# Row offsets stored and loaded in runs and two borders without GpSimd's drain; the gated product in runs of four, its end by bank

## The edit

Row offsets: `st` (128 x 26) is transposed on TensorE, copied by ScalarE to 26 rows of 128, and stored by two DMAs whose runs in HBM are 64 numbers (256 bytes), in place of four DMAs of single numbers. In build they are read as 25 rows of 128 numbers, subtracted as rows, and the degrees are transposed back on TensorE. The blocks of `prepare` and `order_again` end without GpSimd's drain; SyncE then waits in `prepare` for the stores of the offsets. Gated product: `turn_g` and `use` come in runs of four steps; the last 28 uses come bank by bank, and the turning back of a bank stands behind the products of the next.

```diff
-        block = l.block()
+        block = l.block(no_gpsimd_drain=True)          # prepare and order_again
...
-            sp.wait_ge(s["find"], 8)
-            view = st_dram.rearrange("(j a h y) -> a h y j", j=NJ, a=2, h=2)
-            for a in range(2):
-                for h in range(2):
-                    sp.dma_start(view[a, h], st[SLOTS * a:SLOTS * a + SLOTS, h:2 * NJ:2],
-                                 allow_slow_non_contiguous=True).then_inc(k["starts"], 16)
+            sp.wait_ge(s["wht_act"], len(cuts) + 1)
+            view = st_dram.rearrange("(j a h y) -> h j a y", j=NJ, a=2, h=2)
+            for h in range(2):
+                sp.dma_start(view[h], st_rows[h:2 * NJ:2, :].rearrange("j (a y) -> j a y", a=2)).then_inc(k["starts"], 16)
             sp.wait_ge(s["stored"], 32)
+            sp.wait_ge(k["starts"], 32)
...
+            act.wait_ge(s["wht_pe"], len(cuts) + 1)
+            nc.scalar.activation(st_rows, ps[0:2 * NJ, 0, 0:P], ACT.Copy).then_inc(s["wht_act"], 1)
...
+            pe.wait_ge(s["find"], 8)
+            nc.tensor.transpose(ps[0:2 * NJ, 0, 0:P], st[:, :], k["ident"][:]).then_inc(s["wht_pe"], 1)
...
-            sp.dma_start(low_st[:], st_dram[0:NP].rearrange("(c p) -> p c", p=P), allow_slow_non_contiguous=True).then_inc(s["deg"], 16)
-            sp.dma_start(deg[:], st_dram[1:NP + 1].rearrange("(c p) -> p c", p=P), allow_slow_non_contiguous=True).then_inc(s["deg"], 16)
+            sp.dma_start(low_row, st_dram[0:NP].rearrange("(c p) -> c p", p=P)).then_inc(s["deg"], 16)
+            sp.dma_start(high_row, st_dram[1:NP + 1].rearrange("(c p) -> c p", p=P)).then_inc(s["deg"], 16)
...
-                    nc.tensor.transpose(ps[0:1, PR, 0:P], mx[:], k["ident"][:]).then_inc(s["peak"], 1)
+                    nc.tensor.transpose(ps[0:1, PR, 0:NB], mx, k["ident"][0:NB, 0:NB])
+                    nc.tensor.transpose(ps[:, PR, P:P + NB], deg_row, k["ident"][0:NB, 0:NB]).then_inc(s["peak"], 1)
...
-            for q in range(0, len(steps), 2):
-                for after in (q + AHEAD, q + AHEAD + 1):
-                    if after < len(steps):
-                        turn_g(after)
-                for now in (q, q + 1):
-                    if now < len(steps):
-                        use(now)
+            in_turn = len(steps) - AHEAD
+            for q in range(0, in_turn, RUN):
+                for after in range(q + AHEAD, min(q + AHEAD + RUN, len(steps))):
+                    turn_g(after)
+                for now in range(q, min(q + RUN, in_turn)):
+                    use(now)
+            copied(len(steps) - 2)
+            copied(len(steps) - 1)
             for bank in range(4):
-                back(bank)
+                for b in range(NB - AHEAD // NC, NB):
+                    for i in range(2 * bank, min(2 * bank + 2, NC)):
+                        use(b * NC + i)
+                if bank:
+                    back(bank - 1)
+            back(3)
...
-                act.wait_ge(s["used"], len(steps) - NC + min(2 * bank + 2, NC))
+                act.wait_ge(s["used"], len(steps) - AHEAD + AHEAD // NC * min(2 * bank + 2, NC))
```

More of the change, by code:

```diff
@@ L81, in sem, with block @@
         return self.ctx.enter_context(self.nc.semaphore(f"{self.name}_{name}"))
-    def block(self):
-        return self.ctx.enter_context(self.nc.Block())
+    def block(self, **how):
+        return self.ctx.enter_context(self.nc.Block(**how))
 @contextmanager
@@ L183, in prepare @@
         gdiag = l.sb("gdiag", [P, EA, P])
+        st_rows = gdiag[0:2 * NJ, 0, :]
         rdiag = attr[:, 0:7 * 32, :].rearrange("p t a -> p (t a)").rearrange("p (i n) -> p i n", i=7)
@@ L554, in order_again @@
         search = Search(nc, l, k, dst_dram, masks)
-        block = l.block()
+        block = l.block(no_gpsimd_drain=True)
         counted = []
@@ L635, in _ @@
                         pool.wait_ge(s_out[p][h], 16 * HALF * LOOPS)
+                        pool.wait_ge(s_turn[p][h], LOOPS + 1)
                 search.pool(pool)
@@ L646, in _ @@
             with only_if(sp, flag):
-                sp.wait_ge(k["starts"], 64)
+                sp.wait_ge(k["starts"], 32)
                 for g, (j0, j1) in enumerate(GROUPS[:PROMPT]):
@@ L700, in build @@
         y = [l.sb(f"y{i}", [P, 1024]) for i in range(2)]
-        low_st, mx, top = sim[0][:, 0:NB], sim[0][:, NB:NB + 1], sim[0][0:1, NB + 1:NB + 4]
+        low_row, high_row, deg_row = (sim[0][0:NB, P * i:P * i + P] for i in range(3))
+        mx, top = sim[0][0:NB, 3 * P:3 * P + 1], sim[0][0:1, 3 * P + 1:3 * P + 4]
         rel, qt, rest = y[0][:, 0:512], y[0][:, 512:1024], y[1][:, :].rearrange("p (a n) -> p a n", a=2)
@@ L997, in count_degrees @@
                 dve.wait_ge(s["deg"], 32)
-                c(nc.vector.tensor_tensor(deg[:], deg[:], low_st[:], ALU.subtract))
-                c(nc.vector.tensor_reduce(mx[:], deg[:], AX.X, ALU.max))
+                c(nc.vector.tensor_tensor(deg_row, high_row, low_row, ALU.subtract))
+                c(nc.vector.tensor_reduce(mx, deg_row, AX.X, ALU.max))
             def count_rounds():
@@ L1003, in count_rounds @@
                 dve.wait_ge(s["peak"], 1)
-                c(nc.vector.tensor_reduce(top[:, 0:1], ps[0:1, PR, 0:P], AX.X, ALU.max))
+                c(nc.vector.tensor_reduce(top[:, 0:1], ps[0:1, PR, 0:NB], AX.X, ALU.max))
                 c(nc.vector.tensor_scalar(top[:, 1:2], top[:, 0:1], SLOTS / 2 - 0.5, 1.0 / SLOTS, ALU.add, ALU.mult))
@@ L1007, in count_rounds @@
                 nc.vector.tensor_copy(table[0:1, 0:1], top[:, 2:3]).then_inc(s["rounds"], 1)
+                nc.vector.tensor_copy(deg[:], ps[:, PR, P:P + NB]).then_inc(s["degs"], 1)
             def scaling(v, b, i):
@@ L1196 @@
 RING = 6
-AHEAD, KEEP = 28, 32
+AHEAD, KEEP, RUN = 28, 32, 4
 def split(nc, c, v, parts, here):
```

## The program it belongs to

```python
x = x + _L0_gnn_ref(h, edge_index, edge_weight, edge_weight_n2, ...)  # similarity-weighted sum over edges
x = x + _L1_gnn_ref(h, edge_index)                                    # three rounds of normalised propagation
x = x + _L2_gnn_ref(h, edge_index, ...)                               # sum of neighbours, then a two-layer MLP
x = x + _L3_gnn_ref(h, edge_index, edge_attr_16, ...)                 # the gated layer:
    gate = sigmoid(edge_feature @ W_edge + b_edge)[:, 0]
    xp = x @ W_node.T + b_node
    summed = segment_sum(gate[:, None] * xp[col], row)
    out = summed / maximum(cnt, 1.0)[:, None]
```

## Where the time went without the edit

| what | us |
|---|---|
| median of 3 runs | 1260.1 (1257.72 to 1262.08) |
| the profiled execution: its time | 1254.54 |
| its span | 1252.9 |
| TensorE busy, VectorE busy, ScalarE busy | 981.5, 965.8, 637.6 |
| TensorE busy in each 20 us from 1100 to 1200 | 20.00, with 0.61 to 0.69 of the DMA engines' time |
| DMA engines' share, 96 to 98 and 98 to 100 | over 1 (several queues), then 0.49, 0.33, 0.15, 0.01 in steps of 2 us up to 108 |
| granted clock of TensorE, 96 to 130 | 0.50; 1.00 from 1080 to 1240 |

### Its profile

The page is one execution under the profiler, slowest core; times in us unless marked ns, Lnnn a source line. Parts: engine busy times, 40 slices in busy tenths (PEclk is TensorE's granted clock), DMA queues, the critical chain, the costliest instruction groups (busy, mean ns, idle before and its releaser), DMA issues. The chain is left out here.

```text
span 1252.9 us, 34953 instructions
## 1 busy us (share of the span) xinstructions
PE 981.5 (78%) x14812; PEld 666.6 (53%) x14812; DVE 965.8 (77%) x1438; ACT 637.6 (51%) x2058; POOL 197.0 (16%) x316
## 2 busy tenths in 40 slices
PE   0881478777777777777777777389999899999997
PEld 0540444444444444444444444189999887754554
DVE  8883799999999999999999998756679624533332
ACT  1841555555555555655555654299993212322221
POOL 4723521112211121111211120000000000000000
PEclk9895688999989898999889999589999898899999
DMA  9936312212321222122321223492000060666611
GB/s 220 251 42 40 121 67 94 81 81 103 137 81 81 81 120 121 81 81 81 140 101 81 81 100 140 152 416 97 2 2 1 29 288 3 216 252 227 251 53 26
DMA packets 37351, 144.75 MB, mean 116 GB/s; under 512 B 21148, under 2 KB 21692, under 8 KB 30268
## 3 DMA queue, kind: packets, MB, share of 16 engines
q1 hardware_dynamic: 32012, 133.20, 29.1%
q0 software_dynamic: 2912, 7.92, 3.2%
q10 hardware_dynamic: 2256, 1.23, 0.4%
HBM read 78.63 MB, written 63.71 MB: 114 GB/s over the span
## 5 line engine op out<-in xcount | busy, mean ns | idle before, releaser
L1086 PEld LDWEIGHTS b_ps<-b_mv,b_soh 64*128 64x128 bf16 x9600 | 170.8, 98 | 138.4 <-DVE b_mv L991 42.8
L1086 PE MATMUL b_ps<-b_mv,b_soh 64*128 64x50 bf16 (+1 forms) x9600 | 198.5, 193 | 31.1 <-DVE b_mv L991 23.3
L1299 PE MATMUL layers_ps<-layers_u,layers_c 128*128 128x192 bf16 x2500 | 214.0, 250 | 11.3 <-ACT layers_u L1492 8.7
L1299 PEld LDWEIGHTS layers_ps<-layers_u,layers_c 128*128 128x128 bf16 x2500 | 210.5, 99 | 17.1 <-DVE layers_y L1632 8.0
L903 ACT ACTIVATE b_c_row<-b_ps 128x300 bf16<-128x300 f32 (+1 forms) x275 | 114.6, 417 | 196.7 <-PE b_ps L1086 192.8
L991 DVE TENSOR_TENSOR b_mv<-b_mv,b_parts 128x2808 bf16<-128x2808 bf16 x100 | 149.4, 1494 | 0.0
L1781 DVE COPY layers_c<-layers_ps 128x512 f32<-128x512 f32 (+1 forms) x87 | 55.4, 636 | 109.7 <-PE layers_ps L1422 109.7
L915 ACT ACTIVATE b_pos<-b_ps,k_coef 128x1024 f32<-128x1024 f32 x100 | 93.0, 930 | 83.4 <-PE b_ps L1086 83.4
L1501 ACT ACTIVATE k_passed<-layers_c 128x128 bf16<-128x128 bf16 x450 | 131.3, 292 | 0.0
L1086 PE MATMUL b_ps<-head_whT,b_wh_b 64*128 64x512 f32 (+1 forms) x350 | 115.0, 706 | 20.5 <-DVE b_sim L1020 14.5
L987 DVE TENSOR_TENSOR b_soh<-k_numbers,b_bits 128x2304 bf16<-128x2304 bf16 x100 | 123.0, 1230 | 0.0
(11 more groups left out here) (261 smaller groups left out, 1202.3 us busy)
## 6 DMA issues: line engine op xcount, KB each, us to landing
layers_c<-g_blocks SPq DMA_DIRECT2D x25, 1600.0 KB, 6.7
g_blocks<-b_g_row SPq DMA_DIRECT2D x13, 1600.0 KB, 8.7
c_blocks<-b_c_row SPq DMA_DIRECT2D x25, 800.0 KB, 3.4
g_blocks<-head_odd SPq DMA_DIRECT2D x12, 1600.0 KB, 8.2
layers_c<-c_blocks SPq DMA_DIRECT2D x12, 1600.0 KB, 26.8
prep_attr<-in_edge_attr SPq DMA_DIRECT2D x2, 1883.0 KB
prep_attr<-in_edge_attr SPq DMA_DIRECT2D x1, 1876.0 KB
rec<-sort_rec SPq DMA_DIRECT2D x1, 1209.0 KB, 4.4
```

What stands on the lines that cost most here:

```text
L1086: return nc.tensor.matmul(out, lhsT, rhs, start=start, stop=True, skip_group_check=True)
L1299: return nc.tensor.matmul(out_, lhsT, rhs, start=start, stop=True, skip_group_check=True)
```

## A guess before measuring

The prediction took the border before build, where engines wait with GpSimd, and an always busy TensorE in the last stage as limits. Savings of 11, 12 and 1.5 us sum to 24.5, from 1260.1 to 1235.6, said as 1236, range 1228 to 1247.

## Measured

Run time went down by 2.5%.

| | before | after |
|---|---|---|
| median, us | 1259.92 (1257.72 to 1262.08, 4 runs) | 1227.82 (1222.5 to 1235.13, 4 runs) |
| ratio of after to before | | 0.9749, 95% interval 0.9706 to 0.9793 |
| span of the profiled execution | 1252.9 | 1233.5 |
| packets under 512 bytes, all packets | 21148, 37351 | 11412, 27665 |
| GpSimd idle between its last gather of preparation and build | 18.33 | 2.82 |

The kernel is faster by 32.1 us, with 26 to 37 us by the interval. In the traces the border is 15.5 us shorter and the product stage 12.3, together 27.8 us.

A forecast was written before the change was run, and what follows sets the result against it.

The forecast's parts named there:

- the sum of 24.5 us: Whole kernel: the savings forecast at the border and in the last stage together, taking 1260.1 us to 1235.6.
- the end by bank: End of the product stage: only the last two of four bank ends stay behind the last product, 1.5 us net.
- 7 us for two borders and a skipped block: Between preparation and build: what remains of 18.33 us, sized from VectorE's 3.34 us behind build; about 11 us saved.
- the other two terms: Last stage: 12 us from turning every four steps instead of two, and 1.5 us net from the end by bank.
- Stores or drain: Border before build: with 256-byte runs and no drain, gathers land sooner and nobody stands behind them; about 11 us for both.
- 37 pairs of changes at 0.325 us: Last stage on TensorE: turning every four steps instead of two takes away about 37 pairs of 0.325, 12 us.
- The 0.214 us for a pass of the product: Last stage: 54 passes in a row take 11.54 us, 0.214 each, so the turn to them costs 0.155.
- The copies did suffice: Last stage: copies by ScalarE and VectorE have the 1.9 us of four uses for the next run, which suffices.
- the loads did follow: Last stage: loads at two thirds of the DMA engines follow a slightly faster TensorE.
- The feared wait for VectorE's copies: Last stage: all four banks fill in one run, the next waits some 0.8 us in each of 37 runs; slower 0.03.
- Its price of 1265 us: Kernel time if runs wait for VectorE's copies and the block change itself, not the drain, sets the border; slower 0.03.
- Hidden work: Row offsets: the new transpose and its eviction, under 1 us, hide under work that is there anyway.

## Afterwards

### Why the prediction came out as it did

**Size and direction.** 1236 us was forecast, from a range of 1228 to 1247; the kernel takes 1227.82 us against 1259.92. Faster was right; the time is 0.2 us under the range's lower end, and the sum of 24.5 us was too small.

**Main cause.** Two causes add up. In the border between preparation and build the four stores of single numbers, 3328 of 4 bytes each, gave the DMA engines work until about 106 us; they landed up to 19.6 us after issue, and the gathers beside them took 14.8 us in the median where they take 3.0 without them. Storing the offsets in runs and leaving out GpSimd's drain shortened the border from 18.33 to 2.82 us; that change alone took the kernel from 1258.87 to 1243.33 us. In the product stage fewer changes between transposes and products (11.4 us), and the end by bank (0.9), cut 161.68 us to 149.36, in the changed kernel and with this part alone (149.35). Together 27.8 us; the times say 32.1 with 26 to 37. The 4 us between are within what builds and layer stages of the same code differ by: 686.7 to 696.2 us for build, 279.4 to 288.7 for the three layers ahead of the product, at granted clocks of 0.95 to 0.92; no run assigns them to the change.

**The step that was mis-sized: what is left of the border.** The prediction took 7 us for two borders and a skipped block, twice the 3.34 us that VectorE idled behind build, and so 11 us of gain. Measured are 2.82 us for both together on GpSimd and 15.5 us of gain. The border behind build still has GpSimd's drain in it, so twice its length was no measure for two borders without one; VectorE was the last engine at work there, so 3.3 us is the whole of that border, and what it holds was not taken apart. The error is 4.5 us, more than the shortfall of the traced sum (27.8 less 24.5), since the other two terms came out 1.2 us smaller together.

**Stores or drain.** The prediction named both and didn't part them. With the stores in runs but the drain kept, the border was 7.37 us: the form of the stores is worth 11.0 us of it, and the drain 4.6 once they are fast. With the element-wise stores kept, and in place of the drain a wait of SyncE until they had landed, it was 16.33 us and the kernel took 1260.71 us, no gain. What leaving out the drain gives over slow stores without that wait was not run. The Trainium skill, DMA: Bandwidth & Descriptors, section "Rules for kernel authors", says that a last dimension that isn't contiguous becomes one descriptor for each element and should be rearranged. The trace agrees: 3392 packets in that stretch before, 78 after.

**The product's runs.** Forecast: 37 pairs of changes at 0.325 us, 12 us. Measured: with a turn every two steps again and all else as changed, the stage takes 11.40 us more, 0.31 for each pair. This step held, and so did its ground, that a run of transposes is 0.107 us each plus a fixed part: sixteen take 1.90 us and thirteen 1.57. The 0.214 us for a pass of the product was luck in part: it divides 11.54 us by the 54 passes that the chain of waits counts, and that stretch has 58, 48 wide and 10 narrow, many of them side by side. Eight passes in 1.87 us against four in 1.01 give 0.215 all the same. The copies did suffice, and the loads did follow: TensorE was busy for the whole of 100 us from 1100 to 1200 with the DMA engines at 0.59. The feared wait for VectorE's copies did not come up. Its price of 1265 us was summed wrongly: it adds some 30 us of waits to 1236 and so keeps the 11 us of the border, which the same sentence gave up; without them it is 1276. The Trainium skill, TensorEngine Tiling (Array Packing), section "Tiling Modes", says that changing the tiling mode drains the TensorE. The transposes use 128 x 128 and the products 128 x 64, and the fixed 0.15 to 0.17 us at each change agrees with it; the runs show that price and not what the engine does in it.

**The end by bank.** Forecast 1.5 us, measured 0.92: VectorE now ends 2.4 us after the last product instead of 5.1, 2.7 us less, but the two turnings back that now stand between products take 0.59 us each in the chain of waits, besides their own changes of shape.

**Hidden work.** The new transpose (0.28 us) and eviction (0.25 us) of the offsets cost nothing that shows: with the border change alone the border is 2.96 us and the gain whole.

### What to carry to other kernels

Look for stores or loads of single numbers ahead of a border: they cost not by their bytes but by what stands behind them, here gathers and a whole block end, and trading the drain for a wait gave 2 us while the slow transfer had still to land. Size a border from one of the same kind: one with the drain took 3.3 us with nothing under way, two without it 2.82. Where TensorE goes to and fro between two shapes of matmul and is the limit, longer runs of each pay a fixed price less often; but work that pairs into the two halves of the array must stay paired.

### What the runs showed of the hardware

- **The drain with short gathers.** With gathers that land in 3.0 us (median), the border with GpSimd's drain took 7.37 us and without it 2.82.
- **Two products of 64 columns side by side.** With a turn after every step, a step of two passes of 512 columns takes 1.00 us alone, and two neighbouring steps, which write the two halves of the partitions, take 1.01 us together. The half is what matters: a wide and a narrow step in the same half take 1.22 us, in different halves 1.00, in the same stage. No run moved two wide steps into one half.
- **The clock over a short border.** TensorE's last matmul of preparation ended near 92.4 us in the changed kernel, and the granted clock was 0.50 (the lower of its two levels, 1.2 GHz) in the stretch from 95.3 to 98.1 and still from 100 to 110, as over the long border before (0.50 from 96 to 130). Cutting TensorE's idle time there from 21.3 to 5.8 us did not keep the clock up.
- **Unchanged code differs more than the two effects' errors.** The three layers ahead of the product took 288.5 us at a granted clock of 0.92 in the trace of before and 279.4 at 0.95 with the product change alone, with the same code and order. The product stage, at a granted clock of 1.00 throughout, repeats to 0.01 us and is the better place to read a small difference.
